# One-core attention and expert kernel: the first stage stores half of each row, and ScalarE makes the residual base inside the attention stage

## The chip, the cores and the metric

The kernel runs on 1 core of one Trainium2 chip. The metric is device microseconds of one execution; the kernel before has a median of 3350.7 us over 3 runs (3346.75 to 3351.81).

## The reference

`x` is 16 sequences of 512 rows of 256 fp32 values. With `_layernorm` over a row, the output is

```python
xn = _layernorm(x, axis=-1)
out = x + attn(xn) + ffn(xn)
```

`attn` layer-normalises `xn` once more (with its own scale and bias), projects it to latents of 128, then to 16 heads of 64 with rotary embedding, takes the softmax of all scores, multiplies by the values and by `w_out`, and adds its input: `out @ w_out.T + xn`.

`ffn` layer-normalises `xn` (with scale and bias), scores it against 8 centroids, gives each expert the 1024 best tokens that are left, and computes `routed + gelu(h @ w1 + b1) @ w2 + b2` for the tokens of each expert, where `routed` are rows of `xn`.

So the output holds `x + 2 * xn` plus the two products. The kernel calls that sum the base. It is affine in the input row: `x * (1 + 2r) - 2 * mean * r`, where `r` is the row's reciprocal deviation. The second normalisation gives `z = (x - mean) * r * r2`; `z` is what attention and the experts start from.

## The kernel before

The program has three stages, each a block of five instruction streams that meet at a barrier at its end. Between them lies `rows_scratch` in HBM, one row of 512 values for each token: `z` in columns 0 to 255 and the base in columns 256 to 511 (`rows_by_seq` is the same by sequence).

**First stage** (`layer_norm_stage`). The 16 sequences go in 4 groups of 4 (`GB`). A sequence is `x[:, k]`, 128 partitions by 4 rows (`TQ`) by 256. All buffers of a group are single: `x`, `zb`, `rows`, `mv`. In a turn of the loop, for group i:

- VectorE waits for `rows_ready`, makes `z` of each sequence into `zb[:, k, q, 0:D]` (L147) and signals `z_ready`. Then `stats(i + 1)` waits for each sequence of the next group in turn, takes its statistics (L119), then aggregates them (L125). After that it copies the routing scores of group i out of PSUM (L157, L161).
- GpSimd turns mean and variance into the factors `rows[:, 0]` (r * r2), `rows[:, 1]` (1 + 2r) and `rows[:, 2]` (-2 * mean * r) in ten small steps, L178 to L194, and signals `rows_ready`.
- ScalarE makes the base of each sequence into `zb[:, k, q, D:2D]` (L204, four instructions), signals `base_ready`, and between the sequences copies the transposed `z` from PSUM with the expert scale and bias (L212).
- TensorE transposes `z` (L228), multiplies with the centroids (L237) and transposes the scores back (L247). It runs two sequences ahead of VectorE's copies.
- SyncE waits for `z_ready` and `base_ready` of sequence k and then loads sequence k of the next group over it (L90); after the four loads it issues the four stores of the group, 1024 KB each (L103). At the end it waits for all stores.

The last turn stands outside the loop: VectorE rounds the attention weights ahead of `z` (L133) and splits them behind it (L138).

**Attention stage** (`attention_stage`). For each sequence b, 8 head pairs p. A single buffer `zr` holds first `z` of the sequence (loaded at L406, transposed by TensorE at L450 for the next sequence, during pair 4), then the base (loaded at L420 as soon as the transposes have read `z`), to which VectorE adds the output projection (L954, `out_done`); SyncE stores it back to columns 256 to 511 (L422). The order of each engine's work is written out by hand in its `body`. On ScalarE a pair is: `rounded` (L661, L662, L665) and `rounded_k` (L670), which round the queries and keys of the next pair, then four exponentials `exps` (L678). `rounded` waits for `qr_ready` and, ahead of L665, for `kr_ready` of GpSimd (L1005); VectorE's `k_rest` (L861) waits for L665. On VectorE each pair begins with a step of the routing search (`route_first`), then `k_rest` and `q_rest`, and ends with `route_second`; the search needs two sequences for one expert, of which the first is called even and the second odd.

**Expert stage** (`ffn_stage`). It gathers rows of `rows_scratch` by expert, both halves, and scatters the results.

## Time and profile before

| | before |
|---|---|
| median of 3 runs | 3350.7 us |
| lowest, highest | 3346.75, 3351.81 us |
| profiled execution, its own time | 3334.88 us |
| its span | 3333.1 us |
| mean granted TensorE clock | 0.962 |
| busy: TensorE, VectorE, ScalarE, GpSimd | 86%, 68%, 44%, 43% |
| DMA, mean | 30 GB/s, 100.81 MB |
| store of `ln_zb`: count, size, median to landing | 16, 1024 KB, 8.6 us |
| load of `ln_x`: count, size, median to landing | 16, 512 KB, 3.4 us |
| load of `at_zr`: count, size, median to landing | 32, 512 KB, 3.4 us |

The profiled execution is 15.8 us shorter than the median of the runs. Times in rows are microseconds from the start of its span. A row of a timeline gives the start, the length from the first to the last instruction of a merged run, the engine, the line, what is written and read, and in brackets how long the engine sat idle before it and what ended that. SPq is SyncE's queue of DMA issues, PE is TensorE, DVE is VectorE, ACT is ScalarE and POOL is GpSimd.

### The profile page before, as it was taken

The page shows a single profiled execution, that of the slowest core. Times are in us where ns is not written, and L with a number is a line of the kernel's source. Part 1 is how long each engine was busy: PE and PEld are TensorE (multiplying, and loading weights), DVE is VectorE, ACT ScalarE, POOL GpSimd, SP SyncE. Part 2 cuts the span into 40 slices and gives each one's busy share as a digit, 9 for nine tenths or more (in the row PEclk, how much of TensorE's full clock was granted, in tenths as well). Part 3 has the DMA queues.
Part 4 walks back from the last instruction along what each step waited for, and adds up shares of the span by engine and source line. Part 5 has one row for each costly group of instructions (what it writes and reads, how often), then busy time and mean ns, then how long its engine had stood idle before and what let it go on. Part 6 is the DMA issues. An engine that isn't in the chain of part 4 may idle for free. (4 is left out here: it accounts for less than half of the span.)

```text
span 3333.1 us, 40785 instructions
## 1 busy us (share of the span) xinstructions
PE 2860.1 (86%) x12466; PEld 1791.9 (54%) x12466; DVE 2280.7 (68%) x3558; ACT 1463.4 (44%) x1959; POOL 1447.2 (43%) x913
## 2 busy tenths in 40 slices
PE   3578888888888898889888989898889899789998
PEld 1244545454545454545454545454545555478887
DVE  4458685868685858586868586867677666456665
ACT  3445353535444545454544444535354545233332
POOL 2135353435353534343534343444444566544432
PEclk8779999999999999999999999999999999889999
DMA  6300000000000000000000000000000000043331
GB/s 233 139 0 7 13 7 14 7 13 7 14 7 13 7 14 7 13 7 14 7 13 1 21 1 13 7 10 11 7 13 7 13 7 13 16 132 100 126 114 39
DMA packets 77828, 100.81 MB, mean 30 GB/s; under 512 B 16688, under 2 KB 60592, under 8 KB 77360
## 3 DMA queue, kind: packets, MB, share of 16 engines
q1 hardware_dynamic: 67248, 72.97, 6.7%
q0 software_dynamic: 10368, 25.21, 2.4%
q8 instruction: 109, 1.79, 0.2%
q14 instruction: 103, 0.84, 0.1%
HBM read 64.57 MB, written 33.59 MB: 29 GB/s over the span
## 5 line engine op out<-in xcount | busy, mean ns | idle before, releaser
L1012 POOL TENSOR_TENSOR at_halves<-at_probs 128x1024 f32<-128x1024 f32 x256 | 608.1, 2376 | 531.6 <-ACT at_probs L678 438.4
L678 ACT ACTIVATE at_probs<-at_ring 128x1024 f32<-128x1024 f32 x512 | 511.7, 1022 | 628.9 <-PE at_ring L514 628.9
L870 DVE TENSOR_REDUCE at_mx<-at_maxima 128x2 f32<-128x1024 f32 x512 | 618.5, 1208 | 96.8 <-PE at_maxima L496 96.4
L496 PE MATMUL at_maxima<-at_kA,at_qC 128*128 128x512 f32 x1024 | 374.1, 448 | 149.9 <-DVE at_mx L870 121.7
L524 PE MATMUL at_out<-at_probs,at_V 128*64 128x512 f32 x2048 | 490.9, 600 | 0.0
L513 PE MATMUL at_ring<-at_qC,at_kA 128*128 128x512 f32 x1024 | 431.2, 421 | 1.1 <-issue 0.5
L514 PE MATMUL at_ring<-at_qD,at_kB 72*128 72x512 f32 x1024 | 415.3, 406 | 0.0
L991 POOL TENSOR_TENSOR at_qD<-at_qr,at_qC 64x512 fp32r<-64x512 f32 x128 | 184.4, 1440 | 462.4 <-ACT at_kA L665 462.1
L861 DVE TENSOR_TENSOR at_kA<-at_kr,at_kA 64x512 fp32r<-64x512 f32 x256 | 192.9, 754 | 245.7 <-ACT at_kA L665 227.5
L496 PEld LDWEIGHTS at_maxima<-at_kA,at_qC 128*128 128x128 f32 x1024 | 170.7, 197 | 289.2 <-DVE at_mx L870 160.1
L998 POOL TENSOR_TENSOR at_qr<-at_rot 128x512 f32<-128x512 f32 x128 | 164.2, 1283 | 285.1 <-DVE at_rot L878 285.1
L513 PEld LDWEIGHTS at_ring<-at_qC,at_kA 128*128 128x128 f32 x1024 | 200.6, 196 | 145.7 <-issue 97.0
L665 ACT CAST at_kA<-at_kr 64x512 fp32r<-64x512 f32 x256 | 157.9, 617 | 264.7 <-POOL at_kr L1005 262.7
L524 PEld LDWEIGHTS at_out<-at_probs,at_V 128*64 128x64 f32 x2048 | 136.0, 137 | 237.8 <-issue 220.4
L534 PE MATMUL at_mixed<-at_halves,ones 128*64 128x512 f32 x1024 | 241.6, 592 | 0.0
L688 ACT COPY at_V<-at_ring 128x1024 f32<-128x1024 f32 x64 | 64.9, 1014 | 389.5 <-PE at_ring L438 389.5
L557 PE MATMUL at_maxima<-at_wo,at_oT 128*128 128x256 f32 x1024 | 225.3, 381 | 0.0
L514 PEld LDWEIGHTS at_ring<-at_qD,at_kB 72*128 72x128 f32 x1024 | 201.0, 196 | 41.1
L878 DVE TENSOR_TENSOR at_rot<-at_mixed,at_cos 128x512 f32<-128x512 f32 x256 | 176.9, 691 | 58.4 <-PE at_mixed L438 52.7
L557 PEld LDWEIGHTS at_maxima<-at_wo,at_oT 128*128 128x128 f32 x1024 | 193.2, 190 | 38.6 <-issue 13.0
L1234 PE MATMUL ff_ps_o<-ff_w,ff_hh 128*128 128x256 f32 x1536 | 201.6, 283 | 9.1 <-DVE ff_hh L1325 9.1
L1234 PEld LDWEIGHTS ff_ps_o<-ff_w,ff_hh 128*128 128x128 f32 x1536 | 197.5, 188 | 19.8 <-DVE ff_hh L1325 11.4
(165 smaller groups left out, 4739.0 us busy)
## 6 DMA issues: line engine op xcount, KB each, us to landing
rows_scratch<-ln_zb SPq DMA_DIRECT2D x16, 1024.0 KB, 8.6
at_zr<-rows_scratch SPq DMA_DIRECT2D x32, 512.0 KB, 3.4
ff_raw<-in_w SPq DMA_DIRECT2D x16, 1024.0 KB, 8.2
ln_x<-in_x SPq DMA_DIRECT2D x16, 512.0 KB, 3.4
rows_scratch<-at_zr SPq DMA_DIRECT2D x16, 512.0 KB, 3.0
raw_wq<-in_wq SPq DMA_DIRECT2D x1, 1024.0 KB
raw_wk<-in_wk SPq DMA_DIRECT2D x1, 1024.0 KB
at_wo<-in_woT SPq DMA_DIRECT2D x1, 1024.0 KB
```

The costliest lines, as they stand in the source:

```text
L496: last = T.matmul(mb[:, i], qC[:, par, head, q * P:(q + 1) * P], kA[:, par, head], start=True, stop=True)
L513: T.matmul(slot[:, head], kA[:, par, head, keys], qC[:, par, head], start=True, stop=False)
L514: last = T.matmul(slot[:, head], kB[0:DH + MROWS, par, head, keys], qD[0:DH + MROWS, par, head], start=False, stop=True)
L524: last = T.matmul(po[head * DH:(head + 1) * DH], V[:, kt, h * DH:(h + 1) * DH], probs[:, p % 2, kt, head], start=(kt == 0), stop=(kt == TQ ...
L534: last = T.matmul(xb[head * DH:(head + 1) * DH], t["ones"][:, 0:DH], halves[:, half, head], start=(half == 0), stop=(half == 1))
L557: last = T.matmul(mb[:, q // 2, (q % 2) * D:(q % 2 + 1) * D], oT[:, p, q * P:(q + 1) * P], wo[:, p], start=(p == 0 and q % 2 == 0), stop=( ...
L678: A.activation(probs[:, p % 2, kt], ring[ring_local(b, "S", p, kt) % 2][:], ACT.Exp, scale=SCALE).then_inc(ring_read, 1)
L861: V_.tensor_tensor(kA[o, par, head], kr[s], kA[s, par, head].bitcast(F32), ALU.subtract).then_inc(alo_ready, 1)
L870: V_.tensor_reduce(mx[:, 2 * j:2 * j + 2], mb[:], AX.X, ALU.max, negate=True).then_inc(m_read, 1)
L991: G.tensor_tensor(qD[0:DH, p % 2, 0], qr[0:DH], qC[0:DH, p % 2, 0].bitcast(F32), ALU.subtract).then_inc(qlo_ready, 1)
L1012: G.tensor_tensor(halves[:, half], probs[:, p % 2, 2 * half], probs[:, p % 2, 2 * half + 1], ALU.add).then_inc(halves_added, 1)
L1234: last = T.matmul(acc(q), xx, ww, start=(f == 0 and m == 0 and q % 2 == 0), stop=(f == NF - 1 and m == 2), skip_group_check=True)
```

## The change

The first stage no longer makes or stores the base. `zb` has 256 columns; the four stores of a group have 512 KB each; SyncE's load and store wait for `z_ready` alone. ScalarE keeps only the copies of the transposed `z`. VectorE copies the two factors of the base, `rows[:, 1:3]`, for all 16 row tiles of a group into a table `base_rows` that stays in SBUF.

In the attention stage the second load of `zr` reads the input `x` instead of the stored base. VectorE copies the sequence's factors (128x8) into `base` at the start of pair 2. ScalarE makes the base in place in `zr` with four instructions (`residual`) behind the exponentials of pair 6. VectorE's last addition waits for `base_ready` instead of `res_loaded`.

```diff
-        zb = sb("ln_zb", [P, GB, TQ, 2 * D])
+        zb = sb("ln_zb", [P, GB, TQ, D])
...
                     sp.wait_ge(sem["z_ready"], GB * i + k + 1)
                     sp.sem_inc(sem["passed"], 1)
-                    sp.wait_ge(sem["base_ready"], GB * i + k + 1)
-                    sp.sem_inc(sem["passed"], 1)
                     if not last:
                         load(i + 1, k)
...
-                    sp.dma_start(t["rows_by_seq"][GB * i + k], zb[:, k]).then_inc(sem[f"stored{k}"], 16)
+                    sp.dma_start(t["rows_by_seq"][GB * i + k][:, :, 0:D], zb[:, k]).then_inc(sem[f"stored{k}"], 16)
...
                 dve.wait_ge(sem["rows_ready"], i + 1)
+                nc.vector.tensor_copy(t["base_rows"][:, :, bass.ds(GB * TQ * i, GB * TQ)],
+                                      rows[:, 1:3].rearrange("p w g t -> p w (g t)")).then_inc(sem["base_ready"], 1)
...
-                act.wait_ge(sem["rows_ready"], i + 1)
-                for j in range(GB + 1):
-                    if j < GB:
-                        act.wait_ge(sem[f"stored{j}"], 16 * i + 16)
-                        for q in range(TQ):
-                            last = nc.scalar.activation(zb[:, j, q, D:2 * D], x[:, j, q], ACT.Identity,
-                                                        bias=rows[:, 2, j, q:q + 1], scale=rows[:, 1, j, q:q + 1])
-                        last.then_inc(sem["base_ready"], 1)
...
-                sp.dma_start(zr[:], t["rows_by_seq"][b][:, :, D:2 * D]).then_inc(res_loaded, 16)
+                sp.dma_start(zr[:], t["x"][b].rearrange("(t p) d -> p t d", p=P)).then_inc(res_loaded, 16)
...
+            def residual(b):
+                act.wait_ge(base_taken, b + 1)
+                act.wait_ge(res_loaded, 16 * b + 16)
+                for q in range(TQ):
+                    last = A.activation(zr[:, q], zr[:, q], ACT.Identity, bias=base[:, 1, q:q + 1], scale=base[:, 0, q:q + 1])
+                last.then_inc(base_ready, 1)
...
+                    if p == 6:
+                        residual(b)
...
+                    if p == 2:
+                        dve.wait_ge(base_ready, b + BASE0)
+                        V_.tensor_copy(base[:], t["base_rows"][:, :, bass.ds(TQ * b, TQ)]).then_inc(base_taken, 1)
                     route_first(i, xs, last_two, PAIRS * odd + p)
...
-                dve.wait_ge(res_loaded, 16 * b + 16)
+                dve.wait_ge(base_ready, b + 1 + BASE0)
```

Beside this the routing steps keep some of their vectors in rows of `ge` instead of `w`, which shrinks from 10 to 7 rows; number, kind and shape of those instructions stay.

Where the change moves instructions, the first place is SyncE's stream in the loop of the first stage. The rows are the last of the four loads of a turn and the first two of its four stores, with what they wait for. Before:

```order
L90 ISA [waits ln_z_ready,ln_base_ready]
L90 DMA ln_x<-in_x 128x4x256
L103 ISA
L103 DMA rows_scratch<-ln_zb 128x4x512
L103 ISA
L103 DMA rows_scratch<-ln_zb 128x4x512
```

and now:

```order
L90 ISA [waits ln_z_ready]
L90 DMA ln_x<-in_x 128x4x256
L101 ISA
L101 DMA rows_scratch<-ln_zb 128x4x256
L101 ISA
L101 DMA rows_scratch<-ln_zb 128x4x256
```

The order is the same; a load waits only for VectorE's `z`, and a store carries 256 columns of each row.

The second place is ScalarE in the attention stage, from the last two exponentials of pair 6 to the first casts of pair 7. Before:

```order
L678 ACTIVATE at_probs<-at_ring 128x1024
L675 REGISTER_ALU
L678 ACTIVATE at_probs<-at_ring 128x1024
L658 REGISTER_ALU
L661 CAST at_qC<-at_qr 64x512
L662 CAST at_qC<-at_qr 64x512
L665 CAST at_kA<-at_kr 64x512
```

and now:

```order
L678 ACTIVATE at_probs<-at_ring 128x1024
L675 REGISTER_ALU
L678 ACTIVATE at_probs<-at_ring 128x1024
L668 ISA
L670 ACTIVATE at_zr<-at_zr,at_base 128x256 x4
L651 REGISTER_ALU
L654 CAST at_qC<-at_qr 64x512
L655 CAST at_qC<-at_qr 64x512
L658 CAST at_kA<-at_kr 64x512
```

Four instructions of 128x256 now stand between the last exponential of pair 6 and the casts with which pair 7 begins.

## Rows read from the trace of the kernel before

**Rows 1.** The page: busy time (share of the span) and instructions of each engine.

```profile
PE 2860.1 (86%) x12466; PEld 1791.9 (54%) x12466; DVE 2280.7 (68%) x3558; ACT 1463.4 (44%) x1959; POOL 1447.2 (43%) x913
```

**Rows 2.** Windows: the three stages; busy time (instructions), granted clock, DMA share, GB/s.

```profile
0.00:142.00 142.00, 69.56 (x256) 32.42 (x256) 69.92 (x232) 58.89 (x100) 31.30 (x45) 0.84 0.59 211
142.00:2911.00 2769.00, 2407.28 (x9778) 1413.84 (x9778) 1960.56 (x2990) 1274.23 (x1680) 1258.71 (x736) 0.97 0.03 10
2911.00:3333.10 422.10, 383.30 (x2432) 345.61 (x2432) 250.20 (x336) 130.30 (x179) 157.18 (x132) 0.96 0.33 103
```

**Rows 3.** Timeline of the first stage, one turn of its loop: start, length, work [idle before].

```profile
28.79 5.25 DVE L147 TENSOR_SCALAR ln_zb<-ln_x,ln_mv,ln_rows 128x256 f32<-128x256 f32 x16 [9.96 <-POOL ln_rows L194]
...
30.04 4.04 ACT L204 ACTIVATE ln_zb<-ln_x,ln_rows 128x256 f32<-128x256 f32 x8
...
32.39 8.89 SPq L90 DMA_DIRECT2D ln_x<-in_x  x4
...
35.74 1.41 DVE L119 BATCH_NORM_STATS2 ln_stats<-ln_x 128x6 f32<-128x256 f32 x4 [1.69 <-DMA ln_x<-in_x]
...
38.60 2.07 ACT L204 ACTIVATE ln_zb<-ln_x,ln_rows 128x256 f32<-128x256 f32 x4
...
41.47 4.28 SPq L103 DMA_DIRECT2D rows_scratch<-ln_zb  x4
...
44.77 1.41 DVE L119 BATCH_NORM_STATS2 ln_stats<-ln_x 128x6 f32<-128x256 f32 x4 [2.32 <-DMA ln_x<-in_x]
...
57.44 5.26 DVE L147 TENSOR_SCALAR ln_zb<-ln_x,ln_mv,ln_rows 128x256 f32<-128x256 f32 x16 [0.44 <-POOL ln_rows L194]
```

**Rows 4.** Timeline: the next turn's end, the last turn's start and the stage's end.

```profile
87.01 5.25 DVE L147 TENSOR_SCALAR ln_zb<-ln_x,ln_mv,ln_rows 128x256 f32<-128x256 f32 x16 [0.40 <-issue]
...
114.66 1.23 DVE L133 CAST at_wq<-raw_wq 128x2048 fp32r<-128x2048 f32 x1
...
128.50 3.54 SPq L103 DMA_DIRECT2D rows_scratch<-ln_zb  x4
...
138.30 0.19 DVE L161 COPY scores<-ln_ps_t 128x32 f32<-128x32 f32 x1 [0.47 <-PE ln_ps_t L247]
...
141.60 6.33 SPq L406 DMA_DIRECT2D at_zr<-rows_scratch  x2
```

**Rows 5.** Timeline, the four first loads; then two windows of the DMA.

```profile
6.26 2.03 SPq L90 DMA_DIRECT2D ln_x<-in_x  x4
...
14.61 2.90 DVE L119 BATCH_NORM_STATS2 ln_stats<-ln_x 128x6 f32<-128x256 f32 x8 [2.00 <-DMA ln_x<-in_x]
...
8.00:10.00 2.00, 0.00 (x0) 0.00 (x0) 0.26 (x1) 0.00 (x0) 0.00 (x0) 1.00 1.09 383
...
10.00:12.00 2.00, 0.00 (x0) 0.00 (x0) 1.94 (x7) 0.00 (x0) 0.00 (x0) 1.00 0.93 285
```

**Rows 6.** Lines of the first stage: a table load, and the small VectorE copy.

```profile
L204 ACT ACT_TABLE_LOAD x4 | 5.1, 1283 | 44.4 <-POOL ln_rows L194 44.4
...
L161 DVE COPY scores<-ln_ps_t 128x32 f32 (+1 forms) x16 | 2.9, 180 | 3.0 <-PE ln_ps_t L247 3.0
```

**Rows 7.** Timeline of ScalarE at pair 7: odd sequence, then even sequence.

```profile
842.87 1.03 ACT L678 ACTIVATE at_probs<-at_ring 128x1024 f32<-128x1024 f32 x1 [1.79 <-PE at_ring L514]
...
847.59 0.62 ACT L665 CAST at_kA<-at_kr 64x512 fp32r<-64x512 f32 x1 [2.42 <-POOL at_kr L1005]
...
1018.07 0.62 ACT L665 CAST at_kA<-at_kr 64x512 fp32r<-64x512 f32 x1 [3.41 <-POOL at_kr L1005]
```

**Rows 8.** Timeline of VectorE at pair 2: odd sequence, then even sequence.

```profile
761.48 1.22 DVE L870 TENSOR_REDUCE at_mx<-at_maxima 128x2 f32<-128x1024 f32 x1 [0.27 <-PE at_maxima L496]
...
930.80 1.23 DVE L870 TENSOR_REDUCE at_mx<-at_maxima 128x2 f32<-128x1024 f32 x1 [0.27 <-PE at_maxima L496]
```

**Rows 9.** Timeline of the score matmuls at the low clock and at the full one.

```profile
79.24 3.58 PE L237 MATMUL ln_ps_s<-ln_normT,centT 128*8 128x512 f32 x4
...
83.15 1.88 PE L237 MATMUL ln_ps_s<-ln_normT,centT 128*8 128x512 f32 x4
```

More of the change, by code:

```diff
@@ L146, in body @@
                     for q in range(TQ):
-                        last = nc.vector.tensor_scalar(zb[:, k, q, 0:D], x[:, k, q], mv[:, k, q, 0:1],
+                        last = nc.vector.tensor_scalar(zb[:, k, q], x[:, k, q], mv[:, k, q, 0:1],
                                                        rows[:, 0, k, q:q + 1], ALU.subtract, ALU.mult)
@@ L198, in _ @@
             with act.Fori(0, B // GB) as i:
[L199 to L214 removed]
+                for k in range(GB):
+                    act.wait_ge(sem["zt_full"], GB * i + k + 1)
+                    act.wait_ge(sem["score_full"], GB * i + k + 1)
+                    for kd in range(KD):
+                        last = nc.scalar.activation(normT[:, k % 2, kd], ps_z[:, k % 2, kd], ACT.Identity,
+                                                    bias=t["ffn_b"][:, kd:kd + 1], scale=t["ffn_g"][:, kd:kd + 1])
+                    last.then_inc(sem["norm_ready"], 1)
         @block.tensor
@@ L292, in attention_stage @@
         mx = sb("mx", [P, MROWS])
+        base = sb("base", [P, 2, TQ])
         probs = sb("probs", [P, 2, TQ, 2, S])
@@ L334, in attention_stage @@
         z_loaded, res_loaded, res_stored, reload = sem("z_loaded"), sem("res_loaded"), sem("res_stored"), sem("reload")
+        base_taken, base_ready = sem("base_taken"), sem("base_ready")
         rt_step, rt_count, rt_list, rt_rows, rt_scattered = [
@@ L549, in earlier @@
                 pe.wait_ge(rt_list, 2 * e + (1 if xs[1] == "even_last" else j + 1))
-                T.matmul(xb[:, 0:NT], t["before"][:], w[:, 8 + j], start=True, stop=True)
-                T.matmul(xb[:, NT:2 * NT], t["ones"][:], w[:, 8 + j], start=True, stop=True).then_inc(x_full, 1)
+                T.matmul(xb[:, 0:NT], t["before"][:], w[:, 5 + j], start=True, stop=True)
+                T.matmul(xb[:, NT:2 * NT], t["ones"][:], w[:, 5 + j], start=True, stop=True).then_inc(x_full, 1)
             def out_pair(b, p):
@@ L755, in route_begin @@
                 link(V_.tensor_scalar(w[:, 0], s, one[:, 2:3], None, ALU.mult))
-                link(V_.tensor_tensor(w[:, 1], w[:, 0], avail[:], ALU.mult))
-                link(V_.tensor_tensor(v[:], w[:, 1], pen[:], ALU.add))
+                link(V_.tensor_tensor(ge[:, 1], w[:, 0], avail[:], ALU.mult))
+                link(V_.tensor_tensor(v[:], ge[:, 1], pen[:], ALU.add))
                 link(V_.memset(cur[:], 0))
@@ L804, in route_choose @@
                 prefix(xs, 0)
-                link(V_.tensor_scalar(w[:, 5], w[:, 5], one[:, 6:7], None, ALU.is_lt))
-                link(V_.tensor_tensor(w[:, 5], w[:, 5], w[:, 8], ALU.mult))
-                link(V_.tensor_tensor(w[:, 9], w[:, 5], w[:, 4], ALU.add))
+                link(V_.tensor_scalar(w[:, 2], w[:, 2], one[:, 6:7], None, ALU.is_lt))
+                link(V_.tensor_tensor(w[:, 2], w[:, 2], w[:, 5], ALU.mult))
+                link(V_.tensor_tensor(w[:, 6], w[:, 2], w[:, 1], ALU.add))
                 dve.sem_inc(rt_list, 1)
@@ L952, in body @@
                 dve.wait_ge(out_full, b + 1 + OUT0)
-                dve.wait_ge(res_loaded, 16 * b + 16)
+                dve.wait_ge(base_ready, b + 1 + BASE0)
                 V_.tensor_tensor(zr[:].rearrange("p (i q) d -> p i (q d)", i=2), zr[:].rearrange("p (i q) d -> p i (q d)", i=2),
                                  mb[:], ALU.add).then_inc(out_done, 1)
-            for signal, count in ((out_done, OUT0), (out_full, OUT0), (o_done, O0), (pv_full, PV0), (start, 1)):
+            for signal, count in ((out_done, OUT0), (out_full, OUT0), (o_done, O0), (pv_full, PV0), (base_ready, BASE0), (start, 1)):
                 dve.sem_inc(signal, count)
@@ L1392, in build @@
         t["before"] = sc("before", [P, P])
+        t["base_rows"] = sc("base_rows", [P, 2, NT])
         t["token_ids"] = sc("token_ids", [P, NT], I32)
```

46 lines of the change are left out of this document (19 added, 27 removed).

## The prediction

> **What bounds the kernel now.** I read the page first, then windows by stage, then timelines. The page gives TensorE 86% of the span and no other engine more than 68% [rows 1], but that mixes three stages. The windows part them: the first stage takes 142 us and has TensorE busy for only 69.6, while the attention stage (2769 us) and the expert stage (422 us) have it busy for 87% and 91% [rows 2]. The DMA engines are busy for 59% of the first stage, 3% of the second. So work taken from the first stage shortens it if it lies on that stage's chain, and work added to the second costs nothing if it lies in a gap of its own engine.
>
> The chain of the first stage is read from one turn of its loop [rows 3]. The turn starts at 28.79, when VectorE makes `z` of four sequences until 34.04. The load of the next group into the first buffer is issued at 32.39, which is 0.29 behind ScalarE's first four instructions (30.04 plus half of 4.04), and not behind `z` of that sequence (28.79 + 5.25/4 = 30.10). The last load waits for ScalarE's last four, which end at 40.67; it is issued by 41.28 and its statistics begin at 44.77, after VectorE sat idle for 2.32. Statistics end at 46.18, 17.39 after the start. From there to the next `z` (57.44) it is 11.26: aggregation and GpSimd's ten steps. The turns take 28.65, 29.57 and 27.65 [rows 3, 4]. **ScalarE's base, through the loads, sets the turn.** It is on the chain three times; the fourth time it holds the final stores, which are issued at 128.50, when the last base is done. They are the last thing the stage waits for: VectorE ends at 138.49, but the next stage's first load is issued at 141.60 [rows 4].
>
> **The turn after the change, three times.** Load k now goes 0.29 behind `z` of sequence k: at 1.60, 2.91, 4.23 and 5.54 from the turn's start. A load issued alone had its data used 3.35 later (32.39 to 35.74); the last one, with the first store issued right behind it, took 44.77 - 40.88 = 3.9 (its issue ends at 41.28 and takes about 0.4). The same distance to the stores stays. So the last data would be there at 5.54 + 3.9 = 9.4. VectorE itself, free at 5.25, does three statistics of 1.41 by 9.5 and the fourth by 10.9. The loads now follow at 1.31 instead of 3 us; one carries 0.52 MB, which at the 383 GB/s of the first loads [rows 5] takes 1.37, so I add 0.2 of queueing: 11.1. Against 17.39 that is 6.3 per turn, three turns, **-18.9**. Behind it the 11.26 stay. VectorE's last score copy ends 0.44 ahead of the next `z`, released by GpSimd [rows 3], so the two chains take about the same time and nothing more is to be had there.
>
> *Bounds of the load.* At best it hides and the fourth statistics end at 10.9: -19.5. At worst it is as slow as in the cold first group: four loads are issued from 6.26 to 8.29 with weight loads right behind them, and the third is used only at 14.61, about 7.3 behind its issue, with the DMA at 285 GB/s between 10 and 12 [rows 5]. With 7.3 the last load is used at 12.8, statistics end at 14.3, and the turn gains 3.1: -9.3. I take the value near the first end because the nearest rows are the loads of this very loop with this kernel's own stores behind them, and the stores are halved.
>
> Here a rule of the Trainium skill bears ("DMA: Bandwidth & Descriptors", section on queues, rings and completion order): on each engine the descriptors of one issuing queue are taken in ring order. By it stores issued behind a load would not hold it, and the sum would be -19.5; the third load of the first group, used 7.3 us after its issue with only later issues to compete, speaks against leaning on it.
>
> **The end of the stage, once.** The stores are issued no later than now, 13.84 us after the casts that open the last turn [rows 4], and carry half: four of 1 MB took from 128.50 to 141.60 at most, 13.1, so four halves take under 7 and land by 135.5, ahead of VectorE's 138.49. The stage then ends with VectorE. The price of passing the barrier shows in no row; I take 0.4, as much as the idle time between GpSimd's signal and `z` [rows 3]: 138.9 instead of 141.6, **-2.7**. Bounds: -3.1 if it takes nothing, -1.7 if it takes 1.4.
>
> **Added in the first stage.** The copy of `base_rows` is 128x32 like the score copies, which take 180 ns [rows 6]. It stands ahead of `z` in all four turns, on the chain: 4 x 0.2 = **+0.8**. ScalarE's table load of 1283 ns [rows 6] stays, ahead of its first copy; at its worst it delays that copy by 1.3, while 4.04 of base no longer stand ahead of it. Nothing for it.
>
> **Moved into the attention stage.** Four ScalarE instructions of 128x256 take 2.07 [rows 3]; there are 16 sequences, 33 us of ScalarE. They stand ahead of pair 7's casts. In an odd sequence ScalarE ends the last exponential at 843.90, does two casts of 0.62 and then sits idle for 2.42 until GpSimd's `kr` [rows 7]; in an even one the same gap is 3.41. `kr` comes from GpSimd, which is freed by that last exponential and not by the two casts, so the gap is real: 2.07 fits into 2.42, with 0.35 left. In the last sequence pair 7 has no casts and ScalarE waits for scores. **Cost nothing**; the cover is that gap, and without it each sequence pays up to 2.07. The input load is issued when `zr` is free as now, some 35 us ahead of pair 6's end, and has the size of the one that it replaces.
>
> VectorE's 128x8 copy at pair 2 is smaller than the 180 ns one and stands ahead of the search step. A few instructions later VectorE sits idle for 0.27 until TensorE's maxima, in odd and even sequences alike [rows 8]: **cost nothing**. Its cover is thin, so the bound is 0 to 14 x 0.3 = 4.2, if the copy brings a semaphore wait of its own with it (the last two sequences search nothing and have more room). The renamed routing rows cost nothing: same instructions.
>
> **Sum:** -18.9 - 2.7 + 0.8 = **-20.8**. Against the profiled execution's own 3334.9 this gives 3314.1. That execution lies 15.8 below the median of the runs, and I carry the difference over to the median: 3350.7 - 20.8 = **3329.9**. A measurement of this kernel can tell about 0.2%, 6.7 us, from no change.
>
> **Rivals.**
>
> *Loads collide.* Loads and stores share the DMA engines and the loads come packed. For it: the 7.3 us of [rows 5]. Against it: the stores are half as big and the rest of this loop's loads took 3.35 to 3.9. It gives -9.3 - 2.7 + 0.8 = -11.2: 3339.5. Chance 0.12.
>
> *The score chain holds the turn.* VectorE's score copies need TensorE's scores of the first two sequences, then a chain through TensorE and ScalarE that ends 0.44 ahead of `z` now. TensorE is granted the lower of its two clocks (1.2 instead of 2.4 GHz) in parts of this stage; the four score matmuls of a sequence take 3.58 at it and 1.88 at the full one [rows 9]. If the denser turn finds two more such sets slow, a turn gains 2 x 1.7 = 3.4 less: -18.9 + 10.2 - 2.7 + 0.8 = -10.6, or 3340.1. For it: one turn is already 0.9 longer than the one before, and its `z` was released by no signal of GpSimd [rows 4]. Against: the gap in which TensorE sits idle before that chain shrinks with the turn. Chance 0.10.
>
> *The residual has no cover (slower).* The place is ScalarE behind pair 6. If the base's 2.07 do not vanish in the wait for `kr`, because `kr` itself comes later or the instructions are slower from the changed source, all 16 sequences pay: +33.1, net +12.3, or 3363.0. It decides from 20.8/16 = 1.3 us per sequence up. A table load of 1283 ns [rows 6] on each side, if this function and the exponential do not share a table, would give nearly the same: 2.07 + 2.57 = 4.64 is 2.22 over the odd gap and 1.23 over the even one, 7 x 2.22 + 8 x 1.23 = 25.4 in all, which ends 4.6 above today. Against it: the same function stands between exponentials today (L634), and no group of the attention stage's lines is a table load. Chance 0.05.
>
> The Trainium skill ("ScalarE: Activation LUTs", section on table sets) has it that the cheap functions, identity among them, are in every set, so that no switch is due; the trace agrees, as no group of the attention stage is a table load although both functions alternate there.
>
> *The change doesn't reach the chain.* If the loads were held by something else than `base_ready`, only the halved stores would count: -2.7 + 0.8, or 3348.8, no change. Against it: load issues follow ScalarE by 0.29. Chance 0.04.
>
> **How the numbers follow.** The forecast has 0.69, which makes the predicted time 3329.9. Its own range is 3326 to 3336: the bounds of the load (0.6 better), of the copy at pair 2 (up to 4.2 worse), and the spread of the runs, some 2.5 either way. The two milder rivals reach to 3340; with the spread 3343. Range **3326 to 3343**, which leaves out the last two rivals and some tail. Faster by over 0.2% (under 3344.0): 0.69 + 0.12 + 0.10, less a little for their tails, **0.88**; within 0.2%: **0.07**; slower: **0.05**.
>
> **What would show it.** In the profile after: turns of about 22.6 us in place of 28.6; loads issued 1.3 us apart right behind `z`; no idle time of VectorE ahead of its statistics, or little; the next stage's first load near 121; about 8.4 MB less moved in all (16 stores of 512 KB less); ScalarE's wait for `kr` in pair 7 of 0.3 and 1.3 us instead of 2.42 and 3.41, with the same time from pair 7 to the next sequence. Wrong would be: an attention stage longer than 2769 us by more than 4, a statistics instruction that waits over 1 us for its load, or a turn over 25 us.

## The result, and the profile after

| | before | after |
|---|---|---|
| median, lowest to highest (12 runs each) | 3349.06 (3332.74 to 3352.96) | 3337.82 (3318.01 to 3339.53) |
| ratio to before | | 0.9964 [0.9946, 0.9982] |
| the same pair again, in a second set (32 and 12 runs) | 3346.81 (3335.22 to 3358.91) | 3329.99 (3322.05 to 3341.01) |
| ratio to before | | 0.9953 [0.9934, 0.9973] |
| profiled execution, its own time, span | 3334.88, 3333.1 | 3338.87, 3337.1 |
| end of the first stage | 141.60 | 125.83 |
| length of the attention stage in it | 2768.9 | 2789.0 |
| DMA in all | 100.81 MB | 92.42 MB |

By the two ratios the change makes the kernel faster by 0.36% and 0.47%, 12 to 16 us, with both intervals clear of 1. The two profiled executions say the reverse, 3338.87 against 3334.88, and the windows of the changed kernel, by the same three stages as [rows 2], show how that comes about:

```profile
0.00:125.80 125.80, 64.85 (x256) 32.51 (x256) 70.17 (x236) 28.25 (x36) 31.30 (x45) 0.88 0.51 171
125.80:2914.80 2789.00, 2425.86 (x9778) 1418.75 (x9778) 1964.23 (x3006) 1306.31 (x1744) 1259.89 (x736) 0.96 0.03 10
2914.80:3337.10 422.30, 382.92 (x2432) 345.34 (x2432) 249.93 (x336) 130.36 (x179) 157.65 (x132) 0.96 0.33 102
```

The first stage is 15.8 us shorter, the expert stage the same, and the attention stage 20 us longer. The last of these does not come from the change's instructions, as the section on the clock shows. So the first stage is read first. One turn of its loop in the changed kernel, the timeline of VectorE and of SyncE's queue, beside [rows 3]:

```profile
29.39 0.18 DVE L142 COPY base_rows<-ln_rows 128x32 f32 x1 [9.97 <-POOL ln_rows L194]
29.53 5.26 DVE L147 TENSOR_SCALAR ln_zb<-ln_x,ln_mv,ln_rows 128x256 f32<-128x256 f32 x16
...
31.18 4.23 SPq L90 DMA_DIRECT2D ln_x<-in_x  x4
35.60 4.50 SPq L101 DMA_DIRECT2D rows_scratch<-ln_zb  x4
...
35.76 2.77 DVE L117 BATCH_NORM_STATS2 ln_stats<-ln_x 128x6 f32<-128x256 f32 x8 [0.96 <-DMA ln_x<-in_x]
39.69 2.95 DVE L117 BATCH_NORM_STATS2 ln_stats<-ln_x 128x6 f32<-128x256 f32 x8 [1.15 <-DMA ln_x<-in_x]
42.78 1.17 DVE L123 BATCH_NORM_AGGREGATE ln_mv<-ln_stats 128x2 f32<-128x6 f32 x16
...
54.00 5.26 DVE L147 TENSOR_SCALAR ln_zb<-ln_x,ln_mv,ln_rows 128x256 f32<-128x256 f32 x16
```

The four loads leave in one run of 4.23 us where they took 8.89, right behind `z`. But VectorE does not run through: after `z` ends at 34.79 it stands idle for 0.96 and later 1.15, both times for a load. Statistics end at 42.64, which is 13.1 us after the start of `z`; it was 17.39, and the prediction had 11.1. The other two turns have their last statistics 13.1 and 12.9 behind the start. From there to the next `z` it is 11.36, and it was 11.26. The turns take 24.47, 24.42 and 24.84 against 28.65, 29.57 and 27.65.

The end of the stage, beside [rows 4]:

```profile
103.26 1.23 DVE L131 CAST at_wq<-raw_wq 128x2048 fp32r<-128x2048 f32 x1
...
111.91 3.40 SPq L101 DMA_DIRECT2D rows_scratch<-ln_zb  x4
...
125.33 0.19 DVE L161 COPY scores<-ln_ps_t 128x32 f32<-128x32 f32 x1 [0.47 <-PE ln_ps_t L238]
...
125.83 6.37 SPq L399 DMA_DIRECT2D at_zr<-rows_scratch  x2
```

The next stage's first load leaves 0.31 behind VectorE's last copy instead of 3.11: the stores are no longer what it waits for. In all:

| piece of the first stage | before | after | difference | predicted |
|---|---|---|---|---|
| start of the first `z` | 28.79 | 29.53 | +0.7 | +0.2 |
| the three turns, `z` to the last turn's casts | 85.87 | 73.73 | -12.1 | -18.5 |
| casts to VectorE's end | 23.83 | 22.26 | -1.6 | +0.2 |
| VectorE's end to the next load | 3.11 | 0.31 | -2.8 | -2.7 |
| the stage | 141.60 | 125.83 | -15.8 | -20.8 |

Five kernels of this study have the same first stage (after, after_again, pool_copy, no_residual, residual_twice), and in their profiles it ends between 124.68 and 127.48. The stage of the kernel before ended at 141.60 and 141.61. So the gain is 14 to 17 us, and 15.8 is one draw of it; a difference under 3 us between two first stages shows nothing by itself.

The -1.6 behind the casts is such a draw. VectorE's first score copy of that turn follows the casts by 14.53 us before and by 14.60 after, so nothing was gained up to there. The rest is TensorE's third set of score matmuls, in the changed kernel, in its second profile and in the kernel before:

```profile
120.02 1.88 PE L228 MATMUL ln_ps_s<-ln_normT,centT 128*8 128x512 f32 x4
...
120.98 2.53 PE L228 MATMUL ln_ps_s<-ln_normT,centT 128*8 128x512 f32 x4
...
131.89 2.97 PE L237 MATMUL ln_ps_s<-ln_normT,centT 128*8 128x512 f32 x4
```

From 120 to 122 the granted clock is 1.00 in the first of these; in the second it is 0.50 from 121 to 122, and in the third 0.50 from 132 to 134. In after_again the piece from the casts to VectorE's end takes 23.85 us, as long as before (23.83).

The loads themselves, from the page's list of DMA issues with the median time to landing:

```profile
ln_x<-in_x SPq DMA_DIRECT2D x16, 512.0 KB, 5.2
rows_scratch<-ln_zb SPq DMA_DIRECT2D x16, 512.0 KB, 7.7
```

A load of `x` lands 5.2 us after its issue, where it took 3.4 before. The stores, with half the bytes, take 7.7 instead of 8.6.

**The moved residual.** ScalarE around the last pair's casts, an odd and an even sequence, beside [rows 7]:

```profile
832.07 2.08 ACT L670 ACTIVATE at_zr<-at_zr,at_base 128x256 f32<-128x256 f32 x4
...
835.75 0.62 ACT L658 CAST at_kA<-at_kr 64x512 fp32r<-64x512 f32 x1 [0.47 <-POOL at_kr L1010]
...
1008.48 0.62 ACT L658 CAST at_kA<-at_kr 64x512 fp32r<-64x512 f32 x1 [1.44 <-POOL at_kr L1010]
```

The four instructions take 2.08, and what is left of the gaps of 2.42 and 3.41 is 0.47 and 1.44. The next exponentials start 8.31 us behind the end of pair 6's last one, and it was 8.33.

**The copy at pair 2**, the timeline of VectorE, beside [rows 8]:

```profile
742.54 0.17 DVE L928 COPY at_base<-base_rows 128x8 f32 x1 [0.15 <-DVE at_rt_cur L776]
...
748.11 1.23 DVE L872 TENSOR_REDUCE at_mx<-at_maxima 128x2 f32<-128x1024 f32 x1
```

It costs 0.32 with its wait, and the 0.27 us in which VectorE waited for the maxima are gone. Pair 2 lasts 17.74 us in both kernels.

### The profile page after: what moved, and what is told of

The parts are those of the page before. It is cut to its first block and busy times, and to the rows that moved or that the text cites. A ratio compares the mean times of both kernels' runs of the same rounds, so it can differ in the third digit from the quotient of the medians.

```text
span 3337.1 us, 40842 instructions
## 1 busy us (share of the span) xinstructions
PE 2873.6 (86%) x12466; PEld 1796.6 (54%) x12466; DVE 2284.3 (68%) x3578; ACT 1464.9 (44%) x1959; POOL 1448.8 (43%) x913
## 2 busy tenths in 40 slices
DMA packets 77828, 92.42 MB, mean 28 GB/s; under 512 B 16688, under 2 KB 68784, under 8 KB 77360
## 5 line engine op out<-in xcount | busy, mean ns | idle before, releaser
L517 PE MATMUL at_out<-at_probs,at_V 128*64 128x512 f32 x2048 | 512.8, 623 | 0.0
```

Source lines behind the costliest of these rows:

```text
L517: last = T.matmul(po[head * DH:(head + 1) * DH], V[:, kt, h * DH:(h + 1) * DH], probs[:, p % 2, kt, head], start=(kt == 0), stop=(kt == TQ ...
```

## The clock: where the attention stage's 20 us come from

Read pair by pair, nearly all pairs last what they lasted, to 0.03 us. Most of the 20 us is one pair in 13 of the first 14 sequences (the fourth in even, the fifth in odd ones) that lasts 19.4 instead of 17.75; the kernel before has one such pair. The stretch between two sequences varies as well, from 42.1 to 43.0 us before and from 42.7 to 43.5 here. The windows of 1 us in one of these, changed kernel:

```profile
928.00:929.00 1.00, 0.47 (x3) 0.03 (x1) 1.00 (x2) 0.00 (x0) 0.74 (x1) 1.00 0.00 0
929.00:930.00 1.00, 0.91 (x3) 0.38 (x5) 0.97 (x3) 0.00 (x0) 0.29 (x1) 0.64 0.00 0
930.00:931.00 1.00, 1.00 (x4) 0.24 (x2) 0.97 (x2) 0.00 (x0) 0.97 (x1) 0.50 0.00 0
```

The granted clock falls to 0.50, the lower of its two levels (1.2 of 2.4 GHz), and is back at 1.00 from 933 on. In the kernel before, at the same piece of the program, the clock does not fall, here or in the next windows:

```profile
939.00:940.00 1.00, 0.77 (x4) 0.29 (x2) 0.89 (x1) 0.00 (x0) 1.00 (x1) 1.00 0.00 0
940.00:941.00 1.00, 0.60 (x3) 0.28 (x5) 0.97 (x3) 0.00 (x0) 0.08 (x1) 1.00 0.02 8
```

What TensorE did ahead of it is the same in both. It sat idle for 0.86 us, worked for some 1.7 and sat idle for 0.63; the second of these, changed kernel and kernel before:

```profile
929.09 0.27 PE L494 MATMUL at_maxima<-ident,at_mx 128*8 128x128 f32 x1 [0.63 <-DVE at_mx L872]
...
940.39 0.27 PE L501 MATMUL at_maxima<-ident,at_mx 128*8 128x128 f32 x1 [0.63 <-DVE at_mx L870]
```

Theory A for this was that the change shifts VectorE's work (the copy stands in that stage) and so lets TensorE idle a little longer in one place. Theory B was that an execution meets such falls or not, whatever the kernel. Both kernels were run again as they are, and a third with the copy on another engine.

**before_again**, the kernel before, unchanged.

> The kernel before once more, for a second trace. Theory A (VectorE's 0.3 us copy at pair 2 brings a short stretch at the half clock into pair 3 or 4 of nearly every sequence, 1.6 us each): this kernel has none outside the sequences' starts, the attention stage takes 2769 us again. Theory B (such stretches come and go from execution to execution in either kernel): the attention stage may take anything from 2769 to 2790 here.

**after_again**, the changed kernel, unchanged.

> The changed kernel once more, for a second trace. Theory A: again 14 or so pairs longer by 1.6 us, attention stage about 2789 us. Theory B: the number differs by more than 3 from the 14 of the first trace. First stage in both cases within 0.5 us of 125.8. Time 0.996 of the kernel before.

**pool_copy**, the copy of the factors at pair 2 on GpSimd:

```diff
-                    if p == 2:
-                        dve.wait_ge(base_ready, b + BASE0)
-                        V_.tensor_copy(base[:], t["base_rows"][:, :, bass.ds(TQ * b, TQ)]).then_inc(base_taken, 1)
...
+                    if p == 2:
+                        pool.wait_ge(base_ready, b + BASE0)
+                        G.tensor_copy(base[:], t["base_rows"][:, :, bass.ds(TQ * b, TQ)]).then_inc(base_taken, 1)
```

> The changed kernel with the 128x8 copy of the base's factors on GpSimd instead of VectorE. Theory A: the pairs 3 and 4 take 17.7 to 17.9 us again, attention stage 2769, time 3318 (0.990 to 0.992 of the kernel before). Theory B: the same time as the changed kernel, 0.996, within 0.2%.

All the runs of this study together (times in us; each ratio is to runs of the kernel before from the same set; the stages are those of the one profiled execution of each; no_residual leaves out the residual, so its output is not the reference's):

| kernel | median | ratio to before | first stage ends | attention stage |
|---|---|---|---|---|
| before | 3349.06 | | 141.60 | 2768.9 |
| before_again | 3350.63 | 1.0014 [0.9994, 1.0035] | 141.61 | 2773.9 |
| after | 3337.82 | 0.9964 [0.9946, 0.9982] | 125.83 | 2789.0 |
| after_again | 3329.99 | 0.9953 [0.9934, 0.9973] | 127.44 | 2773.8 |
| pool_copy | 3328.2 | 0.9948 [0.9929, 0.9968] | 127.48 | 2782.1 |
| late_stores | 3327.77 | 0.9954 [0.9935, 0.9972] | 124.08 | 2782.4 |
| full_stores | 3327.7 | 0.9954 [0.9938, 0.9971] | 124.86 | 2773.3 |
| first_alone (one run) | 3345.81 | | 132.96 | 2789.0 |
| x_ahead | 3325.93 | 0.9936 [0.9911, 0.9961] | 118.79 | 2790.9 |
| before_x_ahead | 3328.71 | 0.9948 [0.9928, 0.9969] | 119.01 | 2790.8 |
| residual_twice | 3330.4 | 0.9954 [0.9938, 0.997] | 125.5 | 2790.8 |
| no_residual | 3328.84 | 0.9949 [0.9932, 0.9965] | 124.68 | 2790.7 |
| x_pipe | 3318.16 | 0.9926 [0.9902, 0.9951] | 108.26 | 2788.7 |
| x_pipe_again | 3309.05 | 0.9898 [0.9878, 0.9919] | 107.05 | 2776.8 |

Theory A falls: the same changed kernel has 2789.0 and 2773.8; with the copy on GpSimd it has 2782.1; and before_x_ahead, whose attention stage is that of the kernel before and has no such copy, has 2790.8, with long pairs at the same places as in the changed kernel's first trace. The extra length comes and goes in steps of about 1.6 us, each a pair with a stretch of the half clock. Seven of the fourteen traces (2788.7 to 2790.9) have them at the fourth and fifth pairs in nearly every sequence; in the other seven (2768.9 to 2782.4) they are fewer and scattered. This is also the spread of the times: the changed kernel's 12 runs lie between 3318.01 (mean granted clock 0.963) and 3339.53 (0.957), and the kernel before, in the 32 runs of the second set, between 3335.22 (0.961) and 3358.91 (0.955). What decides in an execution whether the clock falls was not found. One profiled execution therefore says nothing of a change of 20 us in this stage, while the length of the first stage repeats to 2.8 us and the ratios over many runs hold.

## Experiments on the first stage

The load term was predicted at -18.9, and the statistics of the three turns end 12.1 us earlier. Of the 6.8 us between, 5.8 are statistics that end at 13.1, 13.1 and 12.9 instead of 11.1, where VectorE waits for loads. The other 0.9 was never there: the prediction took 17.39 for all three turns of the kernel before, and in the third, whose `z` starts at 87.01 [rows 4], the last statistics are

```profile
102.08 1.41 DVE L119 BATCH_NORM_STATS2 ln_stats<-ln_x 128x6 f32<-128x256 f32 x4 [2.50 <-DMA ln_x<-in_x]
```

which end 16.48 behind it. Theory C: the stores, issued directly behind the loads, take DMA time from them. Theory D: the loads hold each other, now that they leave 1.3 us apart.

**late_stores**: SyncE issues the stores only when the last load has landed.

```diff
+                if not last:
+                    sp.wait_ge(sem[f"x_loaded{GB - 1}"], 16 * i + 32)
+                    sp.sem_inc(sem["passed"], 1)
                 for k in range(GB):
```

> The changed kernel, but SyncE issues a group's stores only when the last load of the next group has landed. Theory C (the stores behind the loads hold the loads): statistics end 11.1 us after the start of z instead of 13.1, turns of 22.7 instead of 24.5 us, first stage 5 to 6 us shorter. Theory D (the four loads hold each other, being issued 1.3 us apart): statistics end at 13 as now and turns stay at 24.5; the stage is not shorter.

Its timeline, first turn:

```profile
29.31 5.26 DVE L150 TENSOR_SCALAR ln_zb<-ln_x,ln_mv,ln_rows 128x256 f32<-128x256 f32 x16
35.55 1.41 DVE L120 BATCH_NORM_STATS2 ln_stats<-ln_x 128x6 f32<-128x256 f32 x4 [0.98 <-DMA ln_x<-in_x]
37.51 4.19 DVE L120 BATCH_NORM_STATS2 ln_stats<-ln_x 128x6 f32<-128x256 f32 x12 [0.55 <-DMA ln_x<-in_x]
...
40.48 3.40 SPq L104 DMA_DIRECT2D rows_scratch<-ln_zb  x4
```

and the loads in its page:

```profile
ln_x<-in_x SPq DMA_DIRECT2D x16, 512.0 KB, 5.3
```

Statistics end 12.4, 12.4 and 12.6 behind `z`, and the turns take 23.74, 23.74 and 23.16. In the fifteen turns of the five kernels with the changed first stage they end at 12.6 to 13.2, in the mean 12.9. So the stores cost about 0.5 us a turn, and C explains that much. VectorE's own work, without any wait, ends at 10.5 (x_ahead, below); 1.9 us remain for D. For D speaks that the loads still land after 5.3 us at the median with no store behind them, against 3.4 in the kernel before, where they left 3 us apart. No run spaces all four loads out with the rest unchanged, so D is argued and not shown, and first_alone, below, speaks against it for one wait. The Trainium skill ("DMA: Bandwidth & Descriptors", section on queues, rings and completion order) has descriptors of one issuing queue taken in ring order on each engine; the prediction read from this that stores behind the loads cost the loads nothing. The traces agree for the greater part: full_stores, below, shows that their size costs nothing, while late_stores shows about 0.5 us a turn for their being there.

**full_stores**: the stores carry 1024 KB again, of which columns 256 to 511 are zeros; the attention stage overwrites them.

```diff
-        zb = sb("ln_zb", [P, GB, TQ, D])
+        zb = sb("ln_zb", [P, GB, TQ, 2 * D])
...
-                    sp.dma_start(t["rows_by_seq"][GB * i + k][:, :, 0:D], zb[:, k]).then_inc(sem[f"stored{k}"], 16)
+                    sp.dma_start(t["rows_by_seq"][GB * i + k], zb[:, k]).then_inc(sem[f"stored{k}"], 16)
```

> The stores of the first stage carry 1024 KB again (columns 256 to 511 hold zeros, which the attention stage overwrites), the loads still follow z alone. Theory C, the stores behind the loads hold the loads: with twice the bytes the statistics end later than the 13.1 us after the start of z seen with half stores, by 0.7 us or more, turns 25.2 us or longer, and the last stores (four of 1 MB, issued near 112) end near 125, so that the stage is 3 us or more longer: ratio to after +0.1%. Theory D, the four packed loads hold each other: turns stay 24.4 to 24.8, and only the end of the stage can change, by 0 to 1 us. In both the earlier loads, not the halved stores, carry most of the 15.8 us that the first stage gained.

Its timeline, first turn and end of the stage:

```profile
28.39 5.25 DVE L148 TENSOR_SCALAR ln_zb<-ln_x,ln_mv,ln_rows 128x256 f32<-128x256 f32 x16
...
41.53 1.16 DVE L124 BATCH_NORM_AGGREGATE ln_mv<-ln_stats 128x2 f32<-128x6 f32 x16
...
109.41 3.50 SPq L101 DMA_DIRECT2D rows_scratch<-ln_zb  x4
...
124.36 0.19 DVE L162 COPY scores<-ln_ps_t 128x32 f32<-128x32 f32 x1 [0.47 <-PE ln_ps_t L240]
...
124.86 0.39 SPq L401 DMA_DIRECT2D at_zr<-rows_scratch  x1
```

Statistics end 13.0, 12.8 and 13.2 behind `z`, as with half stores, and the next stage's first load again leaves 0.31 behind VectorE. Four stores of 1 MB, issued from 109.41 on, have landed by 124.55; before they were issued from 128.50 on. The ratio is the changed kernel's own. **The halving of the stores, by which the change is named, gives nothing that was measured**: what counts is that loads and stores no longer wait for ScalarE.

**first_alone**: SyncE issues the second load of a group when the first has landed.

```diff
+                    if not last and k == 1:
+                        sp.wait_ge(sem["x_loaded0"], 16 * i + 32)
+                        sp.sem_inc(sem["passed"], 1)
                     if not last:
                         load(i + 1, k)
```

> After, but in the first stage SyncE issues the second load of a group only when the first has landed. Theory D, packed loads hold each other: the first load alone is used 3.35 us behind its issue again (4.6 in after), so VectorE has no idle time ahead of the first statistics, or under 0.1; the later loads come late and the turn is longer, 25 us or more. Rival: the first load takes 4.6 us also alone, since z is written beside it or for another cause, and the 0.96 us of idle time stays.

VectorE, its first statistics in the first and in the second turn:

```profile
36.03 1.41 DVE L120 BATCH_NORM_STATS2 ln_stats<-ln_x 128x6 f32<-128x256 f32 x4 [1.12 <-DMA ln_x<-in_x]
...
62.33 1.39 DVE L120 BATCH_NORM_STATS2 ln_stats<-ln_x 128x6 f32<-128x256 f32 x4
```

The answer is divided. In the first turn the rival holds: the first load, issued at 31.29, is used only 4.7 us later although it is alone. In the second and third turn it is there in time (issued at 58.79, used at 62.33), but so it is in the changed kernel, with three loads behind it. So D does not act on the first load; it can act only on the second to fourth, and of the first turn's waits in late_stores (0.98 and 0.55) the larger is not its work. Why one load in the first turn takes over 4.5 us, where it took 3.35 in [rows 3], stays open. The later loads come late, as expected, and the turns take 27.5, 26.8 and 26.5 us.

**x_ahead**: `x` of all sequences has its own place in the first stage, and the loads of the next group are issued when the statistics of this one are done, some 11 us before the `z` of this one.

```diff
-        x = sb("ln_x", [P, GB, TQ, D])
+        x = sb("ln_x", [P, B, TQ, D])
...
+                if not last:
+                    sp.wait_ge(sem["stats_ready"], i + 1)
+                    sp.sem_inc(sem["passed"], 1)
+                    for k in range(GB):
+                        load(i + 1, k)
+
                 for k in range(GB):
...
                     sp.wait_ge(sem["z_ready"], GB * i + k + 1)
                     sp.sem_inc(sem["passed"], 1)
-                    if not last:
-                        load(i + 1, k)
```

> All 16 sequences of x have a place of their own in the first stage, and the four loads of the next group are issued as soon as the statistics of this one are done, ahead of z. Theory D (and C): no statistics instruction waits for its load, statistics end 10.9 us after the start of z, turns 22.4 us, the stage 6 us shorter than after's: about 3324 where after is 3330. Rival, the score chain holds the turn: the statistics end at 10.9 but z is then released by VectorE's last score copies, and the turns stay at 23.5 to 24.5: gain 0 to 3 us.

```profile
29.66 5.25 DVE L148 TENSOR_SCALAR ln_zb<-ln_x,ln_mv,ln_rows 128x256 f32 x16
34.83 5.32 DVE L118 BATCH_NORM_STATS2 ln_stats<-ln_x 128x6 f32 x16
40.29 1.17 DVE L124 BATCH_NORM_AGGREGATE ln_mv<-ln_stats 128x2 f32<-128x6 f32 x16
51.38 0.18 DVE L143 COPY base_rows<-ln_rows 128x32 f32 x1 [0.75 <-POOL ln_rows L195]
```

These rows of its VectorE timeline show no wait for a load: `z`, 5.3 us of statistics, aggregation. Statistics end 10.5 behind the start of `z`, 0.4 below what the prediction called the best case. The turns take 21.96 and 21.94 (21.10 to the last casts), and the stage ends 7.0 us before the changed kernel's, and 5.9 to 8.7 before those of the five kernels with that first stage. `z` is released by GpSimd, so the score chain is not what holds these turns. The time falls less clearly, 0.9936 against 0.9953 and 0.9964, because 7 us are 0.2% and the intervals are as wide.

**before_x_ahead**: the same, made in the kernel before, with ScalarE's base and the full stores in the first stage and without any of the change. GpSimd waits at the end of each group until the base has been made, since it writes the factors that the base reads.

```diff
-        x = sb("ln_x", [P, GB, TQ, D])
+        x = sb("ln_x", [P, B, TQ, D])
...
+                pool.wait_ge(sem["base_ready"], GB * i + GB)
+                pool.sem_inc(sem["passed"], 1)
```

> The kernel before, with ScalarE's base and the full stores in the first stage, but x of all 16 sequences has a place of its own there, and the next group's loads are issued when this group's statistics are done. Theory: only the wait of the loads for the base was on the chain. Statistics end 10.9 us after the start of z, turns 22.0 to 23 instead of 28.6, and the end of the stage gains at most the 2.7 us of its last stores: the stage ends at 120 to 124 instead of 141.6, attention and expert stage as before; ratio 0.994 to 0.995, as after's or a little better. Rival, ScalarE's base ahead of its first copies holds the score chain: turns of 25 us or more, stage end above 130, ratio 0.997.

```profile
29.44 5.26 DVE L148 TENSOR_SCALAR ln_zb<-ln_x,ln_mv,ln_rows 128x256 f32 x16 [10.10 <-POOL ln_rows L195]
...
51.77 5.26 DVE L148 TENSOR_SCALAR ln_zb<-ln_x,ln_mv,ln_rows 128x256 f32 x16 [2.86 <-POOL ln_rows L195]
```

Turns of 22.33 and 22.31 (19.45 to the last casts), stage end at 119.01: 22.6 us less than before, more than the change gives, with all 33 us of base still on ScalarE in this stage. ScalarE's work was not what held the turns; the single buffer of `x` was, which tied the loads to the base's reading. In the whole time the two are not told apart: 0.9948 here, 0.9964 and 0.9953 for the change.

**residual_twice**: ScalarE passes `zr` through four more instructions ahead of the residual.

```diff
                 for q in range(TQ):
+                    last = A.activation(zr[:, q], zr[:, q], ACT.Identity)
+                last.then_inc(res_passed, 1)
+                act.wait_ge(res_passed, b + 1)
+                for q in range(TQ):
```

> ScalarE first passes zr through Identity unchanged (four more instructions of 128x256, and one semaphore between them and the residual), in the same place of each sequence: 2.1 to 2.2 us more. The cover that is left ahead of the cast of kr is 0.47 in an odd sequence and about 1.4 in an even one. Theory A, that wait is on the chain: +1.7 in 7 odd and +0.7 in 8 even sequences, +17 us in all, ratio to after 1.005. Rival B, the 0.84 us that ScalarE waits for TensorE before the next exponential is slack too: +0.8 and 0, +6 us in all. Rival C, ScalarE is far from the chain here: 0.

```profile
832.36 1.34 ACT L670 ACTIVATE at_zr<-at_zr 128x256 f32<-128x256 f32 x4
833.73 2.08 ACT L674 ACTIVATE at_zr<-at_zr,at_base 128x256 f32<-128x256 f32 x4
...
836.95 0.62 ACT L658 CAST at_kA<-at_kr 64x512 fp32r<-64x512 f32 x1
```

The extra work was smaller than expected: without a scale and a bias read from SBUF the four take 1.34, not 2.1. It uses up the 0.47 of the odd sequence (the cast no longer waits), so the last cast ends 0.9 later; the next exponential starts 8.3 us behind the end of pair 6's last one in both kernels, for it had 0.84 us of its own to wait for TensorE. Sequences last what they lasted. So theory A, by which the wait for `kr` is on the chain, falls. Rival B fits, with an addition too small to reach its end: 1.34 is just what 0.47 and 0.84 hide. Rival C would look the same, and an addition that goes beyond was not tried. The cover in an odd sequence is 2.42 and 0.84, about 3.3 us or more, and not 2.42.

**no_residual**: the four instructions left out, so that the output holds `x` in place of the base.

```diff
-                for q in range(TQ):
-                    last = A.activation(zr[:, q], zr[:, q], ACT.Identity, bias=base[:, 1, q:q + 1], scale=base[:, 0, q:q + 1])
-                last.then_inc(base_ready, 1)
+                act.sem_inc(base_ready, 1)
```

> Leaves out ScalarE's residual: the output holds x itself in place of the base. All else stays (VectorE's copy of the factors, the load of x, the waits). Theory A, the residual lies wholly in the wait for kr: that wait is 2.4 to 2.5 and 3.4 us again, and pairs 6 and 7 last as long as in after; the time is after's within 0.2%. Rival: the residual costs something per sequence although the wait hides it (0.1 to 0.3 us), 2 to 5 us less.

```profile
834.93 0.62 ACT L658 CAST at_kA<-at_kr 64x512 fp32r<-64x512 f32 x1 [2.43 <-POOL at_kr L1008]
```

The gap is 2.43 again, the ratio 0.9949 beside 0.9953, and the attention stage takes 2790.7 us beside the 2790.8 of residual_twice, with the same long pairs: the residual's price is nothing that can be measured.

**x_pipe**: with `x` resident, means and factors of all groups get a place too, and VectorE takes the statistics of the group after the next between the score copies of this one, so that GpSimd's ten steps run beside it. The stage's loops are unrolled for this.

```diff
                         nc.vector.tensor_copy(scoreT[:, k % 2], ps_s[:, k % 2]).then_inc(sem["score_copied"], 1)
+                        if left >= 2:
+                            stats(i + 2, k)
+                    elif left >= 2:
+                        aggr(i + 2)
```

> x_ahead, with the statistics of the group after the next taken between the score copies of this group, so that GpSimd's ten steps (10 us) run beside VectorE's work of another group; means and factors have a place for each group, the loops of SyncE, VectorE and GpSimd in this stage are unrolled. Theory, the turn of x_ahead (22.0) is VectorE plus GpSimd in a row: now VectorE's own 15.4 us (z 5.3, statistics 5.3, aggregation 1.2, score copies 3.5) or the score chain sets it, turns 15.4 to 18, and the stage ends 8 to 13 us before x_ahead's 119. Rival, the score chain through TensorE, ScalarE and VectorE is 10 to 11 us behind the start of the copies and takes the place at once: turns 20 to 22, gain 0 to 4 us.

```profile
48.23 5.36 DVE L153 TENSOR_SCALAR ln_zb<-ln_x,ln_mv,ln_rows 128x256 f32<-128x256 f32 x16
55.10 0.68 DVE L161 COPY ln_scoreT<-ln_ps_s 8x512 f32<-8x512 f32 x1 [1.51 <-PE ln_ps_s L241]
...
66.65 5.36 DVE L153 TENSOR_SCALAR ln_zb<-ln_x,ln_mv,ln_rows 128x256 f32<-128x256 f32 x16
```

The turns take 19.69 and 18.42, and 17.38 to the last casts; the waits that are left are for TensorE's scores. That is between the two expectations: a little over the 18 of the theory in the first two turns. The stage ends at 108.26, 33 us before the kernel before.

> The same kernel as x_pipe, to see whether its lead over x_ahead stands: the first stage ends at 108 to 109 us (after 125.8, before 141.6), the attention stage at 2774 to 2791 depending on how many pairs meet a stretch of the half clock, ratio 0.990 to 0.994.

The second set gives 3309.05 and 0.9898 with the stage's end at 107.05. Its two ratios lie below those of the changed kernel, the second with its whole interval: this version is the best of the study.

## Why the prediction was right, and where it was off

The direction, the chain and the stage were right: 0.36% and 0.47% faster, from the first stage alone. The numbers by its steps:

- **The turn after the change** is the step that missed. It took 3.9 us for the last load from issue to use, plus 0.2 of queueing, from loads that had left 3 us apart; loads that leave 1.3 us apart land after 5.2 us at the median, and VectorE waited 2.1 us a turn for them. Statistics end 12.9 to 13.1 behind `z`, not 11.1. Beside this the base was 0.9 us too long in one turn: it took the first turn's 17.39 three times, and the third had 16.48. The three turns with their copies gave 12.1 us instead of 18.5. The result lies between the forecast and its own lower bound (statistics at 14.3), so both ends were right and the value taken was too near the good one. The rows of the cold first group, set aside as worse than this loop, were half right.
- **The rival of colliding loads** named the mechanism with the price 3339.5. The trace gives it about two thirds of the way: the statistics of the first two turns end 4.3 us earlier, where the forecast had 6.3 and the rival 3.1. Load against store is the small part of it, about 0.5 of 2.4 us (late_stores). That the rest is load against load is argued, not shown, and the first turn's wait for a load that was alone stays open.
- **The rival of the score chain** is real but small. In after_again four score matmuls were slow and `z` was released by no signal of GpSimd; from its timelines of TensorE and VectorE:

```profile
46.54 3.58 PE L228 MATMUL ln_ps_s<-ln_normT,centT 128*8 128x512 f32 x4
...
54.48 0.18 DVE L142 COPY base_rows<-ln_rows 128x32 f32 x1 [0.44 <-issue]
```

  That turn took 25.55 us, 1.1 more than its like, which had 2.66 for the same matmuls. It is not why after_again's stage ends 1.6 later: both traces reach the last turn's casts at the same time, 103.29 and 103.26, and the 1.6 come behind them, from the matmuls shown with the table.
- **The end of the stage**: 2.8 against 2.7, as worked out. The reason given with it, halved stores, was not needed (full_stores). The other 1.6 us in the table, from the casts to VectorE's end, were luck: the clock in the last turn of that one profile, and not there in after_again.
- **Added in the first stage**: a copy shows as 0.13 us of delay each, 0.5 in all instead of 0.8. The first `z` came another 0.6 later, half of it because the first load was issued at 6.60 instead of 6.26; in after_again it came 0.3 later in all, and in no_residual and residual_twice, with the same first stage, at 28.09 and 27.82, earlier than before. So this is the spread of the first loads and not the change's.
- **The residual hidden**: 0.47 and 1.44 left where 0.35 and 1.3 were expected, and nothing to be measured when it is left out. The cover is larger than given, by the 0.84 at the next exponential.
- **The copy at pair 2**: nothing, and the thin cover is used up to the last 0.27.
- **The tests named beforehand** did their work unequally. A statistics instruction waited more than 1 us for a load, which rightly marked the load term as wrong. An attention stage over 2773 us was named as well and came (2789), yet it marks only which execution was profiled.

The predicted 3329.9 stands beside medians of 3337.8 and 3330.0. The stage's own gain in the first pair of profiles, 15.8 us, is 0.47%, which lies within both intervals. That the time predicted was met by the second set owes something to the base: it started from 3350.7, while the later sets of the kernel before have medians from 3341.6 to 3350.6 (3346.8 beside after_again), and a gain sized 5 us too large made up for it.

## What to carry to other kernels

When a wait delays transfers, cost the new arrival by what the same transfers take when they leave packed, not by what they took when the wait had spread them: here 5.2 us instead of 3.4. Ask then whether the wait needs the work moved at all. Here the loads waited because a single buffer was still being read; a second place for it, in a stage with SBUF to spare, shortened the stage by more (22.6 us against 15.8) than taking the reader away, and opened the way to overlapping the groups (33 us).

Before a difference of a stage in two profiled executions is read as the change's, profile both kernels again. This holds for a small gain too: the 1.6 us behind the casts looked like the change's and were not.

## What the runs showed of the hardware

- The granted clock falls to half for stretches that lengthen a pair by about 1.6 us, after the same idle time of TensorE (0.86 and 0.63 us) that passes without a fall in another execution; the attention stage takes 2768.9 to 2790.9 us so, with the undisturbed pairs of the same length.
- Stores behind a load matter little and their bytes not at all: with stores of 512 or of 1024 KB right behind the loads the statistics end at the same point, and with stores held back until the loads have landed about 0.5 us a turn earlier. Loads of 512 KB land after 3.4 us at the median where they leave 3 us apart and after 5.2 us where they leave 1.3 us apart.
- Behind the copy at pair 2 the next two instructions of the search take 1.25 and 0.62 us instead of 0.17 and 1.70 (kernel before, 755.79 and 756.00). The sum stays; the reason was not looked for.
- ScalarE's Identity on 128x256 takes 335 ns without, 520 ns with a scale and bias read from SBUF (1.34 and 2.08 for four).
